# A two-layer recurrent network: the bias in PSUM columns of its own, and a VectorE sum over six terms

## The chip, the cores and the metric

The kernel runs on one NeuronCore of one Trainium2 chip. The metric is the device time of one execution in microseconds (us), lower is better. Each version is timed several times and the median is compared. One more execution is recorded by the hardware profiler; all rows of a trace come from such an execution.

## The reference

Two residual recurrent layers over x of shape (2, 2048, 512), that is batch B = 2, 2048 time steps, 512 features, all in fp32:

```
def layer(x, h0, Wx, Wh, b):                 # Wx, Wh: 512 x 512, b: 512
    xW = einsum('ntd,dh->nth', x, Wx) + b
    h = h0
    for t in range(2048):
        h = tanh(h @ Wh + xW[:, t]);  out[:, t] = h
    return out
x = x + layer(x, cond, L0_Wx, L0_Wh, L0_b)
x = x + layer(x, cond, L1_Wx, L1_Wh, L1_b)
```

## The kernel before, in words

**Numbers.** TensorE multiplies in fp16. Every fp32 operand is split in a high and a low fp16 part (S = 2), so each product becomes matmuls of the two weight parts with the two data parts. The weights are scaled by 4096 (WSCALE), and the tanh scales back. The data parts stand side by side in columns, the weight parts are added up in PSUM, and the sum over the two data columns is VectorE's.

**Tiles.** The 512 features are four blocks of 128 partitions (M = 4). Time goes in chunks of U = 16 steps, C = 128 chunks. Two halves (H = 2) of two blocks each are followed separately, so that the first half of a new state can be on its way while the second is still multiplied.

**The projection** (`project`, L428 to L442) makes x @ Wx + b for a whole chunk of one layer, in one PSUM bank (`xw_bank`). It begins with one bias matmul (L431): `b_part` holds the bias, in three fp16 parts on 12 of the 128 rows, and `b_select` is 4096 where a row belongs to a column, so one matmul with 128 moving columns puts the bias on the HI column of every (block, step, batch). It carries start=True, which opens the whole bank: what is written first after it overwrites, what is written again adds. The 32 matmuls of L437 (4 output blocks, 4 input blocks, 2 weight parts) follow, 64 moving columns each (16 steps, 2 data parts, 2 batch elements), all with start=False. A chunk's columns in the bank are ordered (m, u, s, b), GROUP = U * S * B = 64 to a block.

**The recurrent step** (`step` on TensorE, L444 to L464) makes h @ Wh in two other banks: 32 matmuls of 32 moving columns (L452). Of the 32 columns of `h_wide` only the first four are the state (2 parts, 2 batch elements); the others are zeros, written once (L336). TensorE waits for each half of the state (`h_ready`) and tells VectorE when each half of the product is complete (`z_ready`).

**The sum** (`total`, L387; instruction L389) is one tensor_reduce of VectorE to each half of a step: it adds four terms to each of its 4 results (2 blocks, 2 batch elements): the two data columns of h @ Wh and the two of the projection. `z_terms` (L99) writes these as one access pattern over both banks. ScalarE then takes the tanh three times: to fp16 as the state's high part (L309), to fp32 in PSUM (L311), from which VectorE subtracts the high part to get the low one (`remainder`, L395), and to fp32 for the result (L316). GpSimd makes the next layer's input (L221 to L228), adds the states to the output (L234) and splits x (L206, L208).

**The order.** There is no planner; the order of each engine's queue is written out. Layer 1 runs one chunk behind layer 0. TensorE runs: project(0), 16 steps of layer 0 alone (L470 to L473); project(0) for chunk 1 (L476); then a loop of 127 passes (L483): project(1), 16 pairs of steps that alternate between the layers (1,024 matmuls), project(0); at the end project(1) (L499) and 16 steps of layer 1 alone. So `project` is executed 2 + 2 * 127 + 1 = 257 times. In the alternating part each layer's sum, tanh and remainder run while TensorE multiplies for the other layer; in the two stretches with one layer alone TensorE waits for them.

**Waits at a projection.** TensorE waits for the split input (`x_ready`) and for the last sum that read the bank (`sum_ready`, h = 1), before the projection overwrites it. Before its first projection it also waits for `b_select` and for VectorE's split of the bias (`b_step`); before the loop it waits for layer 1's.

Of the kernel before, what the change touches and what calls it, by code (L numbers as in the profile page):

```python
# [5 lines left out]
def residual_rnn_pair(nc, x_t, cond_t, wx0, wh0, b0, wx1, wh1, b1, out_t):  # L6
# [12 lines left out]
    P = 128  # L19
    D = wx0.shape[0]  # L20
    M = D // P
    B = cond_t.shape[1] // M
    U = 16
    CW = M * U * B
    C = x_t.shape[1] // CW
    S = 2
    HI, LO = 0, 1
# [4 lines left out]
    V = 8  # L32
    PARTS = tuple(slice(u, u + 4) for u in range(0, U, 4))
    BANK = 512
    GROUP = U * S * B
    MH = M // H
    L = (0, 1)
    WSCALE = 4096.0
# [13 lines left out]
    with ExitStack() as ctx:  # L52
        def sb(name, shape, dt):
            return ctx.enter_context(nc.sbuf_tensor(name, shape, dt))
# [4 lines left out]
        def per_layer(make, name, *args):  # L59
            return [make(f"{name}{l}", *args) for l in L]  # L60
# [6 lines left out]
        w_part = {(kind, l): sb(f"w_part_{kind}{l}", [P, M, S, D], fp16) for l in L for kind in ("x", "h")}  # L67
# [3 lines left out]
        b_part = per_layer(sb, "b_part_", [P, P], fp16)  # L71
        b_select = sb("b_select", [P, M, U, B], fp16)
        x_part = per_layer(sb, "x_part_", [P, M, U, S, B], fp16)
# [7 lines left out]
        banks = ctx.enter_context(nc.psum_tensor("banks", [P, (H + 1) * len(L) * BANK], fp32))  # L81
# [8 lines left out]
        def z_bank(l, h):  # L90
            return (l * (H + 1) + H * h) * BANK

        def xw_bank(l):
            return (l * (H + 1) + 1) * BANK

        def xw_at(l, m):
            return xw_bank(l) + m * GROUP

        def z_terms(l, h, u):  # L99

            first, second = sorted((z_bank(l, h), xw_at(l, h * MH) + u * S * B))
            return bass.AP(banks, first, [[(H + 1) * len(L) * BANK, P], [GROUP, MH], [1, B],
                                         [second - first, 2], [B, S]])


        cond_loaded = sem("cond_loaded")
# [27 lines left out]
        def half(h):  # L134
            return slice(h * MH, (h + 1) * MH)
# [10 lines left out]
        def chunks_done(c):  # L146
            return (c + 1) * U

        def used(l, c, part):
            return (c + 1 + l) * U + (PARTS[part].start + 1)  # L150
# [4 lines left out]
        @block.sync  # L155
        def _(sp):
            def load_weights(kind, l, w, loaded):

                for h in range(H):
                    sp.dma_start(w_f32[kind, l][:, half(h), :],  # L160
                                 w[l].rearrange("(k p) n -> p k n", p=P)[:, half(h), :]).then_inc(loaded[l][h], 16)

            def load_bias(l):
                for part in range(BPARTS):
                    sp.dma_start(b_f32[l][32 * part:32 * part + M, :],
                                 bias[l].rearrange("(m p) -> m p", p=P)).then_inc(b_loaded[l], 16)

            load_weights("x", 0, wx, wx_loaded)
            sp.dma_start(X[:, 0:FIRST], x_t[:, 0:FIRST]).then_inc(x_first_loaded, 16)
            sp.wait_ge(zeroed, 1)  # L170
            load_bias(0)
            sp.dma_start(cond[:, :], cond_t).then_inc(cond_loaded, 16)
            load_weights("h", 0, wh, wh_loaded)
            load_bias(1)
            load_weights("x", 1, wx, wx_loaded)
            load_weights("h", 1, wh, wh_loaded)
            sp.dma_start(X[:, FIRST:], x_t[:, FIRST:]).then_inc(x_rest_loaded, 16)
            c = 0
            for n in STORES:

                sp.wait_ge(h_used[1][-1], used(1, c + n - 1, len(PARTS) - 1))
                sp.dma_start(out_t[:, c * CW:(c + n) * CW], X[:, c * CW:(c + n) * CW]).then_inc(stored, 16)
                c += n
            sp.wait_ge(stored, 16 * len(STORES))
# [146 lines left out]
        def _(dve):  # L331
# [55 lines left out]
            def total(l, h, u, now):  # L387
                dve.wait_ge(z_ready[l][h], now)
                nc.vector.tensor_reduce(z_sum[l][u % 2][:, half(h), :], z_terms(l, h, u), AX.XY,  # L389
                                        ALU.add).then_inc(sum_ready[l][h], 1)  # L390
# [34 lines left out]

        @block.tensor
        def _(pe):
            def project(l):  # L428

                into = banks[:, xw_bank(l):xw_bank(l) + M * GROUP]  # L430
                last = nc.tensor.matmul(into.rearrange("p (m u s b) -> p m u s b", m=M, u=U, s=S)[:, :, :, HI, :],  # L431
                                        b_part[l][:, :], b_select[:, :, :, :],
                                        start=True, stop=False, skip_group_check=True)
                for m in range(M):
                    for k in range(M):
                        for w in range(S):
                            last = nc.tensor.matmul(  # L437
                                banks[:, xw_at(l, m):xw_at(l, m) + GROUP],
                                w_part["x", l][:, k, w, m * P:(m + 1) * P],
                                x_part[l][:, k, :, :, :].rearrange("p u s b -> p (u s b)"),  # L440
                                start=False, stop=(m, k, w) == (M - 1, M - 1, S - 1), skip_group_check=True)
                last.then_inc(proj_done[l], 1)  # L442

            def step(l, n, odd):  # L444

                def multiply(hk, *blocks):

                    for m in blocks:
                        at = z_bank(l, m // MH) + m % MH * GROUP
                        for k in range(hk * MH, (hk + 1) * MH):  # L450
                            for w in range(S):
                                last = nc.tensor.matmul(  # L452
                                    banks[:, at:at + NW], w_part["h", l][:, k, w, m * P:(m + 1) * P],
                                    h_wide[l][odd][:, k, :], start=(hk, m % MH, k, w) == (0, 0, 0, 0),
                                    stop=(hk, m % MH, k, w) == (H - 1, MH - 1, M - 1, S - 1), skip_group_check=True)
                    return last


                pe.wait_ge(h_ready[l][0], n + 1)
                multiply(0, 0, 1, 2)  # L460
                pe.wait_ge(h_ready[l][1], n + 1)
                multiply(1, 0, 1).then_inc(z_ready[l][0], 1)
                multiply(0, 3)
                multiply(1, 2, 3).then_inc(z_ready[l][1], 1)  # L464

            pe.wait_ge(select_step, 1 + BPARTS)
            pe.wait_ge(b_step, B_STEPS)
            pe.wait_ge(wx_ready[0], M)
            pe.wait_ge(x_ready[0], chunks_done(0))
            project(0)  # L470
            pe.wait_ge(wh_ready[0], M)
            for t in range(U):
                step(0, t, t % 2)  # L473
            pe.wait_ge(x_ready[0], chunks_done(1))
            pe.wait_ge(sum_ready[0][-1], U)
            project(0)  # L476
            pe.wait_ge(b_step, 2 * B_STEPS)
            pe.wait_ge(wx_ready[1], M)
            pe.wait_ge(wh_ready[1], M)

            end = pe.alloc_register("end")

            with nc.Fori(1, C, engines=(mybir.EngineType.PE,)) as c:  # L483
                begin = pe.snap(c * U)
                pe.wait_ge(x_ready[1], chunks_done(c - 1))
                pe.wait_ge(sum_ready[1][-1], begin)
                project(1)
                pe.reg_mov(end, begin + U)
                with nc.Fori(begin, end, V, engines=(mybir.EngineType.PE,)) as n:
                    for v in range(V):  # L490
                        step(0, n + v, v % 2)
                        step(1, n + v, v % 2)
                pe.wait_ge(x_ready[0], chunks_done(c + 1))
                pe.wait_ge(sum_ready[0][-1], begin + U)
                project(0)

            pe.wait_ge(x_ready[1], chunks_done(C - 1))
            pe.wait_ge(sum_ready[1][-1], C * U)
            project(1)  # L499
            for u in range(U):  # L500
                step(1, C * U + u, u % 2)
# [27 lines left out]
```

## Time and profile before

| | |
|---|---|
| median of 3 runs | 3595.25 us (3593.8 to 3595.35) |
| the profiled execution | 3597.16 us, its span 3595.4 us |
| mean granted TensorE clock | 0.997 |
| PE (TensorE matmul) busy | 3561.8 us, 99% |
| ACT (ScalarE) busy | 2756.0 us, 77% |
| DVE (VectorE) busy | 2385.4 us, 66% |
| POOL (GpSimd) busy | 700.0 us, 19% |
| L452, recurrent matmuls | x131072, 128x32 |
| L437, projection matmuls | x8224, 128x64 |
| L431, bias matmuls | x257, 128x128 |

The span is the time between the first and the last instruction of the trace. Busy time is the union of an engine's instructions. Matmuls are pipelined, so the duration of one (176 ns for L452) is much longer than the distance from one to the next; distances are read from starts, or from the length of a piece of the chain of waits divided by its count. That chain is followed back from the last instruction to what released each one, and shows which work the end of the kernel hangs on. "PEld" is TensorE's weight load, which overlaps PE.

### The profile page before, as it was taken

Reading aid. Unit: us, or ns where it says so; the run is one execution under the profiler, and the core shown is the slowest. Engines: PE = TensorE matmul, PEld = TensorE weight load, DVE = VectorE, ACT = ScalarE, POOL = GpSimd, SP = SyncE. Lnnn points to the kernel's source line nnn. Section 1 sums busy time; section 2 is a strip of 40 time slices with the busy share of each in tenths; the row PEclk is TensorE's granted clock in tenths of the full one; section 3 lists DMA queues with packets and bytes.
Section 4 is the critical chain, followed back from the end, with each engine's and each line's share of the span. In section 5 each row is a group of like instructions: output and inputs, shape, how many; then the busy total and the mean of one; then the engine's idle time right before and its main releaser. Section 6 shows DMA issues by size and latency. Waiting matters only on the chain.

```text
span 3595.4 us, 332269 instructions
## 1 busy us (share of the span) xinstructions
PE 3561.8 (99%) x139553; PEld 3557.4 (99%) x139553; DVE 2385.4 (66%) x16425; ACT 2756.0 (77%) x20498; POOL 700.0 (19%) x2957
## 2 busy tenths in 40 slices
PE   7999999999999999999999999999999999999998
PEld 7999999999999999999999999999999999999998
DVE  6666666666666666666666666666666666666665
ACT  6777777777777777777777777777777777777776
POOL 2121112111211111111211121112111211121111
PEclk9999999999999999999999999999999999999998
DMA  3000000000000000000000000000000000000000
GB/s 142 0 0 0 0 0 0 0 0 0 23 0 0 0 0 0 0 0 0 0 23 0 0 0 0 0 0 0 0 0 23 0 0 0 0 12 0 6 3 4
DMA packets 3972, 21.26 MB, mean 6 GB/s; under 512 B 472, under 2 KB 1008, under 8 KB 3312
## 3 DMA queue, kind: packets, MB, share of 16 engines
q1 hardware_dynamic: 3952, 20.99, 1.4%
q8 instruction: 13, 0.21, 0.0%
q14 instruction: 7, 0.06, 0.0%
HBM read 12.60 MB, written 8.39 MB: 6 GB/s over the span
## 4 chain that ended last, share of the span: by engine, by line
PE 99%; DVE 1%; issue 0%; ACT 0%; DMA 0%; POOL 0%; SPq 0%; POOLq 0%; ACTq 0%
PE banks L452 91%; PE banks L437 7%; PE banks L431 1%; DVE z_sum L389 0%; DVE h_wide L395 0%; DMA w_f_x<-wx 0%; DVE w_part_h L359 0%; ACT h_wide L309 0%; DVE w_part_x L359 0%; DVE b_tmp L347 0%; ACT h_banks L311 0%; DVE b_rest L352 0%; DVE b_part L350 0%; ACT w_part_x L292 0%; SPq L160 0%
## 5 line engine op out<-in xcount | busy, mean ns | idle before, releaser
L452 PE MATMUL banks<-h_wide,w_part_h 128*128 128x32 f16 x131072 | 3310.4, 176 | 17.9 <-DVE h_wide L395 13.3
L452 PEld LDWEIGHTS banks<-h_wide,w_part_h 128*128 128x128 f16 x131072 | 3296.6, 96 | 22.0 <-DVE h_wide L395 16.4
L309 ACT ACTIVATE h_wide<-z_sum 128x4 f16<-128x4 f32 x8192 | 1694.2, 207 | 830.6 <-DVE z_sum L389 310.6
L389 DVE TENSOR_REDUCE z_sum<-banks 128x4 f32<-128x16 f32 x8192 | 1426.4, 174 | 1051.0 <-PE banks L452 324.8
L395 DVE TENSOR_TENSOR h_wide<-h_banks,h_wide 128x4 f16<-128x4 f32 x8193 | 1281.7, 156 | 151.2 <-ACT h_banks L311 4.1
L311 ACT ACTIVATE h_banks<-z_sum 128x4 f32<-128x4 f32 x8192 | 1295.2, 158 | 0.0
L316 ACT ACTIVATE h_chunk<-z_sum 128x8 f32<-128x8 f32 x4096 | 792.6, 194 | 0.0
L221 POOL TENSOR_TENSOR x_part<-x_next,h_chunk 128x32 f16<-128x32 f32 x512 | 128.9, 252 | 2675.9 <-ACT h_chunk L316 2675.9
L437 PE MATMUL banks<-x_part,w_part_x 128*128 128x64 f16 x8224 | 278.6, 193 | 0.0
L437 PEld LDWEIGHTS banks<-x_part,w_part_x 128*128 128x128 f16 x8224 | 265.7, 98 | 0.0
L234 POOL TENSOR_TENSOR X<-X,h_chunk 128x32 f32 (+1 forms) x512 | 128.1, 250 | 78.5 <-ACT h_chunk L316 25.1
L226 POOL TENSOR_TENSOR x_part<-x_sum,x_part 128x32 f16<-128x32 f32 x512 | 128.7, 251 | 74.0
L223 POOL TENSOR_TENSOR x_sum<-x_next,h_chunk 128x32 f32<-128x32 f32 x512 | 128.5, 251 | 0.0
L228 POOL COPY X<-x_sum 128x32 f32 (+1 forms) x512 | 106.9, 209 | 0.1
L431 PE MATMUL banks<-b_select,b_part 128*128 128x128 f16 x257 | 55.8, 217 | 11.8 <-DVE b_part L350 9.9
L208 POOL TENSOR_TENSOR x_part<-X,x_part 128x128 f16<-128x128 f16 (+1 forms) x128 | 58.7, 459 | 23.8 <-POOL x_part L206 23.8
L206 POOL CAST x_part<-X 128x128 f16 (+1 forms) x128 | 37.3, 291 | 38.1 <-issue 31.1
L214 POOL COPY x_next<-X 128x128 f32 (+1 forms) x128 | 37.0, 289 | 1.1 <-PE banks L437 1.0
L431 PEld LDWEIGHTS banks<-b_select,b_part 128*128 128x128 f16 x257 | 24.7, 96 | 11.9 <-issue 10.3
L359 DVE SCALAR_TENSOR_TENSOR w_part_x<-w_f_x,w_part_x 128x512 f16<-128x512 f32 x8 | 5.4, 696 | 3.4 <-ACT w_part_x L292 3.3
L292 ACT ACTIVATE w_part_x<-w_f_x 128x512 f16<-128x512 f32 x8 | 4.8, 617 | 2.4 <-DMA w_f_x<-wx 2.4
L292 ACT ACTIVATE w_part_h<-w_f_h 128x512 f16<-128x512 f32 x8 | 4.8, 617 | 2.4 <-DMA w_f_h<-wh 2.3
(19 smaller groups left out, 15.2 us busy)
## 6 DMA issues: line engine op xcount, KB each, us to landing
X<-x_t SPq DMA_DIRECT2D x1, 8064.0 KB, 28.2
out_t<-X SPq DMA_DIRECT2D x3, 2048.0 KB, 7.6
w_f_x<-wx SPq DMA_DIRECT2D x4, 512.0 KB, 5.1
w_f_h<-wh SPq DMA_DIRECT2D x4, 512.0 KB, 6.9
out_t<-X SPq DMA_DIRECT2D x1, 1024.0 KB, 4.4
out_t<-X SPq DMA_DIRECT2D x1, 512.0 KB, 2.8
out_t<-X SPq DMA_DIRECT2D x1, 256.0 KB, 2.0
X<-x_t SPq DMA_DIRECT2D x1, 128.0 KB, 5.0
```

What stands on the lines that cost most here:

```text
L221: nc.gpsimd.tensor_tensor(x_part[1][:, :, now, HI, :], x_next[:, :, now, :], h_chunk[0][:, :, now, :], ALU.add).then_inc(x1_sums, 1)
L223: nc.gpsimd.tensor_tensor(x_sum[:, :, now, :], x_next[:, :, now, :], h_chunk[0][:, :, now, :], ALU.add).then_inc(x1_sums, 1)
L226: nc.gpsimd.tensor_tensor(x_part[1][:, :, now, LO, :], x_sum[:, :, now, :], x_part[1][:, :, now, HI, :], ALU.subtract).then_inc(x_ready[1] ...
L234: nc.gpsimd.tensor_tensor(chunk(c)[:, :, now, :], chunk(c)[:, :, now, :], h_chunk[1][:, :, now, :], ALU.add).then_inc(h_used[1][part], U)
L309: nc.scalar.activation(h_part[l][(u + 1) % 2][:, half(h), HI, :], z[:, half(h), :], ACT.Tanh, scale=1.0 / WSCALE)
L311: nc.scalar.activation(h_out(l, h), z[:, half(h), :], ACT.Tanh, scale=1.0 / WSCALE).then_inc(tanh_done[l][h], 1)
L316: nc.scalar.activation(h_chunk[l][:, :, u, :], z[:, :, :], ACT.Tanh, scale=1.0 / WSCALE).then_inc(h_stored[l], 1)
L389: nc.vector.tensor_reduce(z_sum[l][u % 2][:, half(h), :], z_terms(l, h, u), AX.XY, ALU.add).then_inc(sum_ready[l][h], 1)
L395: nc.vector.tensor_tensor(part[:, half(h), LO, :], h_out(l, h), part[:, half(h), HI, :], ALU.subtract).then_inc(h_ready[l][h], 1)
L431: last = nc.tensor.matmul(into.rearrange("p (m u s b) -> p m u s b", m=M, u=U, s=S)[:, :, :, HI, :], b_part[l][:, :], b_select[:, :, :, :] ...
L437: last = nc.tensor.matmul(banks[:, xw_at(l, m):xw_at(l, m) + GROUP], w_part["x", l][:, k, w, m * P:(m + 1) * P], x_part[l][:, k, :, :, :]. ...
L452: last = nc.tensor.matmul(banks[:, at:at + NW], w_part["h", l][:, k, w, m * P:(m + 1) * P], h_wide[l][odd][:, k, :], start=(hk, m % MH, k, ...
```

## The change

GROUP becomes U * TERMS * B = 96 columns to a block, with TERMS = 3: a step has HI, LO and bias columns, two of each. The four blocks fill 384 of the bank's 512 columns. The bias matmul leaves `project` and becomes `place_bias(l)`, called once for each layer: it writes the bias columns, and no later matmul writes them. The 32 projection matmuls write the HI and LO columns alone, 16 runs of 4 adjacent columns with 2 left out between them, where they wrote 64 adjacent ones; the first of the 32 now carries start=True. VectorE's sum takes 6 terms to a result. On the side of the projection these are HI, LO and bias; on the side of h @ Wh the third pair of columns is the product of zero columns of `h_wide`. The blocks of h @ Wh stand 96 columns apart in their banks, not 64.

```diff
-    GROUP = U * S * B
+    TERMS = S + 1
+    GROUP = U * TERMS * B
...
+        def xw_terms(l):
+
+            return banks[:, xw_bank(l):xw_bank(l) + M * GROUP].rearrange("p (m u s b) -> p m u s b",
+                                                                         m=M, u=U, s=TERMS)
+
         def z_terms(l, h, u):
 
-            first, second = sorted((z_bank(l, h), xw_at(l, h * MH) + u * S * B))
+
+            first, second = sorted((z_bank(l, h), xw_at(l, h * MH) + u * TERMS * B))
             return bass.AP(banks, first, [[(H + 1) * len(L) * BANK, P], [GROUP, MH], [1, B],
-                                         [second - first, 2], [B, S]])
+                                         [second - first, 2], [B, TERMS]])
...
+            def place_bias(l):
+                nc.tensor.matmul(xw_terms(l)[:, :, :, S, :], b_part[l][:, :], b_select[:, :, :, :],
+                                 start=True, stop=True, skip_group_check=True)
+
             def project(l):
 
-                into = banks[:, xw_bank(l):xw_bank(l) + M * GROUP]
-                last = nc.tensor.matmul(into.rearrange("p (m u s b) -> p m u s b", m=M, u=U, s=S)[:, :, :, HI, :],
-                                        b_part[l][:, :], b_select[:, :, :, :],
-                                        start=True, stop=False, skip_group_check=True)
                 for m in range(M):
                     for k in range(M):
                         for w in range(S):
                             last = nc.tensor.matmul(
-                                banks[:, xw_at(l, m):xw_at(l, m) + GROUP],
-                                w_part["x", l][:, k, w, m * P:(m + 1) * P],
-                                x_part[l][:, k, :, :, :].rearrange("p u s b -> p (u s b)"),
-                                start=False, stop=(m, k, w) == (M - 1, M - 1, S - 1), skip_group_check=True)
+                                xw_terms(l)[:, m, :, 0:S, :], w_part["x", l][:, k, w, m * P:(m + 1) * P],
+                                x_part[l][:, k, :, :, :], start=(m, k, w) == (0, 0, 0), stop=(m, k, w) == (M - 1, M - 1, S - 1), skip_group_check=True)
                 last.then_inc(proj_done[l], 1)
...
             pe.wait_ge(b_step, B_STEPS)
+            place_bias(0)
             pe.wait_ge(wx_ready[0], M)
             pe.wait_ge(x_ready[0], chunks_done(0))
             project(0)
...
             project(0)
             pe.wait_ge(b_step, 2 * B_STEPS)
+            place_bias(1)
             pe.wait_ge(wx_ready[1], M)
             pe.wait_ge(wh_ready[1], M)
```

## Rows read from the trace of the kernel before

**Rows 1.** The page: the chain that ended last, shares of the span by line.
```profile
PE banks L452 91%; PE banks L437 7%; PE banks L431 1%; DVE z_sum L389 0%; DVE h_wide L395 0%; DMA w_f_x<-wx 0%; DVE w_part_h L359 0%; ACT h_wide L309 0%; DVE w_part_x L359 0%; DVE b_tmp L347 0%; ACT h_banks L311 0%; DVE b_rest L352 0%; DVE b_part L350 0%; ACT w_part_x L292 0%; SPq L160 0%
```

**Rows 2.** The chain, one chunk in order of time: start us, us, what.
```profile
1013.27 0.12 PE banks L431
1013.39 0.93 PE banks L437 x32
1014.32 0.12 PE banks L431
1014.45 0.93 PE banks L437 x32
1015.38 25.63 PE banks L452 x1024
```

**Rows 3.** Windows: busy of PE, PEld, DVE, ACT, POOL; clock, DMA share, GB/s.
```profile
75.00:3537.00 3462.00, 3462.00 (x136107) 3462.00 (x136104) 2312.25 (x15991) 2679.83 (x19988) 676.21 (x2864) 1.00 0.01 2
3580.00:3592.00 12.00, 8.29 (x256) 7.45 (x256) 5.38 (x33) 5.50 (x43) 0.50 (x2) 0.50 0.01 3
```

**Rows 4.** Timeline of PE, the two projections: start us, us, engine, line, operation.
```profile
1013.17 0.22 PE L431 MATMUL banks<-b_select,b_part 128*128 128x128 f16 x1
1013.23 1.09 PE L437 MATMUL banks<-x_part,w_part_x 128*128 128x64 f16 x32
1014.23 0.22 PE L431 MATMUL banks<-b_select,b_part 128*128 128x128 f16 x1
1014.28 1.09 PE L437 MATMUL banks<-x_part,w_part_x 128*128 128x64 f16 x32
```

**Rows 5.** Timeline of all engines, the last steps before a projection.
```profile
1012.21 0.17 DVE L389 TENSOR_REDUCE z_sum<-banks 128x4 f32<-128x16 f32 x1
...
1012.72 0.16 DVE L395 TENSOR_TENSOR h_wide<-h_banks,h_wide 128x4 f16<-128x4 f32 x1
...
1013.10 0.15 DVE L395 TENSOR_TENSOR h_wide<-h_banks,h_wide 128x4 f16<-128x4 f32 x1
1013.14 0.10 PEld L431 LDWEIGHTS banks<-b_select,b_part 128*128 128x128 f16 x1
...
1013.18 0.21 PEld L437 LDWEIGHTS banks<-x_part,w_part_x 128*128 128x128 f16 x4
```

**Rows 6.** Groups of instructions by form: count | busy us, mean ns | idle before.
```profile
L389 DVE TENSOR_REDUCE z_sum<-banks 128x4 f32<-128x16 f32 x8192 | 1426.4, 174 | 1051.0 <-PE banks L452 324.8
L395 DVE TENSOR_TENSOR h_wide<-h_banks,h_wide 128x4 f16<-128x4 f32 x8193 | 1281.7, 156 | 151.2 <-ACT h_banks L311 4.1
L352 DVE TENSOR_TENSOR b_rest<-b_rest,b_tmp 128x128 f32<-128x128 f32 x2 | 0.6, 292 | 0.1
```

**Rows 7.** The chain, one step of layer 1 alone, near the end.
```profile
3575.57 1.05 PE banks L452 x32
...
3576.65 0.17 DVE z_sum L389
...
3576.84 0.17 DVE h_wide L395
...
3577.06 1.05 PE banks L452 x32
```

**Rows 8.** Timeline of PE, the first three projections.
```profile
9.89 0.27 PE L431 MATMUL banks<-b_select,b_part 128*128 128x128 f16 x1 [9.89 <-DVE b_part L350]
9.95 1.91 PE L437 MATMUL banks<-x_part,w_part_x 128*128 128x64 f16 x32
12.37 0.80 PE L452 MATMUL banks<-h_wide,w_part_h 128*128 128x32 f16 x23 [0.51 <-DVE w_part_h L359]
40.41 0.26 PE L431 MATMUL banks<-b_select,b_part 128*128 128x128 f16 x1 [0.36 <-DVE z_sum L389]
40.47 1.91 PE L437 MATMUL banks<-x_part,w_part_x 128*128 128x64 f16 x32
42.19 0.29 PE L431 MATMUL banks<-b_select,b_part 128*128 128x128 f16 x1
```

## The prediction

> **What bounds the kernel now.** I read the shares of the chain first. The reader is to see that matmuls make up nearly all of it: L452 91%, L437 7%, L431 1% [rows 1]. Next the windows: from 75 to 3537 us, PE is busy in all of the 3462.00 us, the granted clock is 1.00 (2.4 GHz), and the other three are idle for a good part [rows 3]. So in the loop TensorE never waits, and only what changes the number or the spacing of its matmuls can move the time. Third, the chain in order of time: a pass of the loop is 25.63 us of recurrent matmuls and two projections of 0.12 + 0.93 us each, 27.73 us in all [rows 2]; 127 passes are 3522 us. In the rest one layer runs alone and TensorE waits for the engines behind it.
>
> **The bias matmul in the loop.** It goes from every projection. Its price is the distance from its start to the next matmul's: 1013.17 to 1013.23 and 1014.23 to 1014.28, so 0.06 and 0.05, and I take 0.055 us [rows 4]. The 0.12 us that the chain gives to it holds more, 0.065 us in which TensorE takes up the waits ahead of a projection [rows 2]. Those waits stay and move to the first projection matmul; its weights lay ready in time, since their load started at 1013.18, one hundredth behind the bias matmul itself [rows 4, 5]. I count nothing of the 0.065 as gained.
>
> How many go: there are 257 now and 2 after. The first execution saves nothing: VectorE's split of the bias releases it at 9.89, and the recurrence behind it waits until 12.37 for the split of the hidden weights [rows 8]. Between its projection and that there are 0.51 us of idle time, so it doesn't matter where the bias stands. The second projection runs at about half the pace: its 32 matmuls and the bias take 40.41 to 42.19, 1.78 us, where those in the loop take 1.06 (1013.17 to 1014.23) [rows 4, 8]; I read that as the lower clock, 1.2 GHz. It loses the distance from 40.41 to 40.47, 0.06 us, perhaps 0.11 by twice the fast one; I take 0.07. The third (layer 1's first, at 42.19) only exchanges its bias matmul for `place_bias(1)`. What remains is 254 projections at the full clock, 253 in the loop and the last one of layer 1: 254 x 0.055 = 13.97 us. Together 14.04 us. With the bounds of the reading, 0.05 and 0.06, it is 12.8 to 15.3.
>
> **The projection matmuls.** They have the same 64 moving columns, so I take their distance as it is: 0.93 / 32 = 0.029 us [rows 2]. What is new is that the output has 2 columns left out after every 4. The trace has no accumulating matmul with a gapped output. The nearest row is the bias matmul itself: it writes 2 columns and leaves out 2, and its 128 columns take 0.055 us, 0.43 ns to a column, where the gapless matmuls take 0.029 / 64, 0.45 ns [rows 2, 4]. So gaps cost nothing there, and that is the value that I take. From below, nothing can be gained: the columns are the same number, and at 2.4 GHz 64 columns alone are 0.0267. From above, the farthest rows are those of a stream at half this rate: at the low clock 32 of them take (1.78 - 0.07) / 32 = 0.053 us [rows 8]. This end is a rival below.
>
> The Trainium skill (PSUM — Partial Sum Buffer, Specifications (TRN2)) says that PSUM is accessed in lines of 8 bytes and that any access pattern with gaps slows matmuls significantly. By this rule the 0.029 us would grow at all 8,224 projection matmuls, and the change would lose; by the row, it wins. I go with the row, which has gaps of the same size (8 bytes) at the same place; but that matmul overwrites where these add, so the rule keeps a chance.
>
> start=True on the first of them and not on the bias is a flag of an instruction that is there anyway: nothing. The waits of GpSimd for `proj_done` come 0.055 us earlier to each projection, and GpSimd is idle for four fifths of the time [rows 3]: nothing. No transfer moves, and no queue of SyncE or GpSimd has anything added.
>
> **VectorE's sum** reads 24 elements to a partition, not 16. The sum of 16 takes 174 ns, a subtraction of 4 takes 156: 18 ns for 12 elements, 1.5 ns each; the subtraction of 128 takes 292, so (292 - 156) / 124 = 1.1 ns each [rows 6]. Eight more are 9 to 12 ns; I take 9. The ends are 0 (it can't become faster by reading more) and, if the whole duration grew with the elements, 174 x 8 / 16 = 87 ns.
>
> In the loop this lies beside TensorE. How much cover there is: layer 0's sum begins at 1012.21, and what it leads to, the remainder of the first half, ends at 1012.72 + 0.16 = 1012.88. The matmuls that would need it, had no projection come, would start where the bias's weight load did, at 1013.14: 0.26 us of room. The second half's remainder ends at 1013.10 + 0.15 = 1013.25 and is needed 12 matmuls of 0.025 us into the step (25.63 / 1024), at 1013.44: 0.19 us [rows 2, 5]. VectorE is in order, so up to two longer sums stand ahead of a remainder, 18 ns. Both ends, 9 and even 87 ns, stay below 0.19 for one sum; two of 87 would just use it up. In the loop I count nothing.
>
> Where a layer runs alone the sum is on the path. A step there is 32 matmuls, the second half's sum (0.17), then the first half's remainder (0.17) which stands behind it on VectorE, and the next matmuls: 1.49 us, and one sum to a step [rows 7]. The granted clock there is 0.50 [rows 3], VectorE's part doesn't hang on it. There are 16 such steps at the start and 16 at the end: 32 x 0.009 = 0.29 us (at 87 ns: 2.8).
>
> **Sum.** Against the profiled execution: 3597.16 - 14.04 + 0.29 = 3583.4 us; its span is 1.8 us less than that execution's time. It is 1.9 us above the median of the runs, so the median after is 3595.25 - 13.75 = 3581.5 us, 0.38% faster. In the trace a pass of the loop should be 27.73 - 0.11 = 27.62 us.
>
> **Rivals.** (a) Gaps cost where the matmul adds. For it: the cited rule, and that no row shows an adding matmul with gaps. Against: the bias row. The price at the slow end is 0.053 - 0.029 = 0.024 us for each of 8,192 projection matmuls: +197 us, so 3581.5 + 197 = 3778 us. It decides from small sizes on: 13.75 / 8192 = 1.7 ns to a matmul cancels the gain, and one column time (1 / 2.4 = 0.42 ns) to each of 16 runs is 6.7 ns, +55 us, 3636 us. This is the mechanism on the other side. 7%.
>
> (b) The bias matmul covers something of the same length: the weights of the first projection matmul, or the taking up of waits and the loop's jump, come late, and the matmul starts where it did. Then only the sum's cost is left: 3595.5 us. Against it: the next weight load starts 0.01 us behind the bias matmul, so it had not been late [rows 5]. 4%, with halves of it inside my range.
>
> (c) The waits' 0.065 us goes too, since it belonged to the bias's own weights: 254 x 0.12 = 30.5 us, 3565 us. Nothing in the rows says so, and the waits remain in the code. 2%.
>
> (d) The sum grows far more than by its elements (by over 0.19 us), and TensorE begins to wait for VectorE. At 0.20 us above now it would cost the 32 lone steps 6.4 us and the loop 0.01 us or more at each of 4,064 half-pairs (2 layers x 2,032 steps), which is 41 us: about 3629 us. Against: 1.1 to 1.5 ns an element [rows 6]. 1%.
>
> **Numbers.** The forecast has 86%, the rivals 14%. Its own range is from the bias's 15.3 us with no cost of the sum, 3580.0, to 12.8 us with 2.8 us of cost, 3585.3; the three runs before lie 1.6 us apart, so I widen the lower end to 3579.0, and give 3579.0 to 3585.5. It leaves out the rivals and a little of its own case, under 2 in 10. A measurement of this kernel can tell about 0.2%, 7.2 us, from no change. Faster by more than that (below 3588.1): forecast and (c), 88%. Within it: (b), 4%. Slower: (a) and (d), 8%.
>
> **What would show it.** In the trace after: two L431 matmuls in all; pieces of L437 x32 in the chain that are still 0.93 us (more refutes the step on gaps); a distance of 27.62 us between passes; a piece of about 0.065 us ahead of them, as waits or as part of the first matmul (0.12 means (b), none means (c)); the mean of L389 at 183 to 186 ns; PE busy without a break from 75 us on (idle time behind L395 means (d)); steps of one layer alone of 1.49 to 1.50 us. I am wrong if the distance of the projection matmuls moves by more than 1 ns, or if the whole distance between passes is not within 27.60 to 27.65.

## The result

| | before | changed |
|---|---|---|
| median, first comparison (6 runs each) | 3593.97 us (3592.07 to 3595.35) | 3579.24 us (3578.06 to 3580.07) |
| ratio, 95% interval | | 0.9961 [0.9951, 0.9971] |
| median, second comparison (27 and 5 runs) | 3595.04 us (3591.23 to 3596.76) | 3579.49 us (3578.98 to 3580.38) |
| ratio, 95% interval | | 0.9958 [0.9945, 0.9972] |
| profiled execution, its span | 3597.16, 3595.4 us | 3578.78, 3577.0 us |

The change makes the kernel 14.7 us faster in the first comparison and 15.6 us in the second, 0.4%. The forecast was 13.75 us faster, 3581.5 us; both medians lie in the stated range, 0.2 and 0.5 us above its lower end.

One pass of the loop in the chain of waits of the changed kernel (start us, us, what), which answers to [rows 2]:

```profile
1035.21 1.96 PE banks L444 x64
1037.17 25.63 PE banks L457 x1024
1062.80 1.95 PE banks L444 x64
```

L444 is what was L437, L457 what was L452, L436 what was L431. The 64 projection matmuls of both layers now follow each other without a bias between them. A pass is 1.96 + 25.63 = 27.59 us, where it was 27.73. Read from the starts of the matmuls, most passes are 27.58 us (117 of 125). The recurrent part has the same length to a hundredth.

Groups of the changed kernel by form (line, engine, operation, shapes, count | busy us, mean ns | idle before), which answer to [rows 6]:

```profile
L457 PE MATMUL banks<-h_wide,w_part_h 128*128 128x32 f16 x131072 | 3310.1, 176 | 17.5 <-DVE h_wide L402 13.6 <-issue 3.1 <-DVE w_part_h L366 0.5
...
L396 DVE TENSOR_REDUCE z_sum<-banks 128x4 f32<-128x24 f32 x8192 | 1494.8, 182 | 953.1 <-PE banks L457 303.3
...
L444 PE MATMUL banks<-x_part,w_part_x 128*128 128x64 f16 x8224 | 272.4, 193 | 1.9 <-POOLq L289 1.5 <-DVE z_sum L396 0.4
```

The sum has 24 elements and takes 182 ns, 8 more. The projection matmul shows 193 ns, as before: the gaps in its output left no mark. Windows of the changed kernel (PE, PEld, DVE, ACT, POOL busy, clock, DMA), which answer to [rows 3]:

```profile
75.00:3517.00 3442.00, 3442.00 (x135774) 3440.86 (x135771) 2384.45 (x15980) 2677.61 (x19975) 676.41 (x2864) 1.00 0.01 2
...
3560.00:3573.00 13.00, 9.26 (x288) 8.38 (x288) 5.89 (x35) 5.64 (x44) 0.50 (x2) 0.50 0.01 3
```

TensorE is still busy without a break through the loop, at the full clock, and at 0.50 of it in the steps of the last layer alone. A step there, in the changed kernel's chain (1.49 to 1.50 us from start to start), answers to [rows 7]:

```profile
3557.09 1.05 PE banks L457 x32
...
3558.17 0.18 DVE z_sum L396
...
3558.37 0.17 DVE h_wide L402
...
3558.59 1.05 PE banks L457 x32
```

### The profile page after: what moved, and what is told of

Read it like the earlier page. It is cut to its first block, busy times and chain, and to the rows that moved or that the text cites. A ratio compares the mean times of both kernels' runs of the same rounds, so it can differ in the third digit from the quotient of the medians.

```text
span 3577.0 us, 331759 instructions
## 1 busy us (share of the span) xinstructions
PE 3544.0 (99%) x139298; PEld 3538.6 (99%) x139298; DVE 2461.0 (69%) x16425; ACT 2755.5 (77%) x20498; POOL 700.7 (20%) x2957
## 4 chain that ended last, share of the span: by engine, by line
PE 99%; DVE 1%; issue 0%; ACT 0%; DMA 0%; POOL 0%; SPq 0%; POOLq 0%; ACTq 0%
PE banks L457 92%; PE banks L444 7%; DVE z_sum L396 0%; DVE h_wide L402 0%; DMA w_f_x<-wx 0%; DVE w_part_h L366 0%; ACT h_wide L316 0%; DVE w_part_x L366 0%; ACT h_banks L318 0%; DVE b_tmp L354 0%; DVE b_rest L359 0%; DVE b_part L357 0%; ACT w_part_x L299 0%; SPq L167 0%; POOLq L53 0%
## 5 line engine op out<-in xcount | busy, mean ns | idle before, releaser
L457 PE MATMUL banks<-h_wide,w_part_h 128*128 128x32 f16 x131072 | 3310.1, 176 | 17.5 <-DVE h_wide L402 13.6
L457 PEld LDWEIGHTS banks<-h_wide,w_part_h 128*128 128x128 f16 x131072 | 3296.5, 96 | 21.5 <-DVE h_wide L402 16.7
L396 DVE TENSOR_REDUCE z_sum<-banks 128x4 f32<-128x24 f32 x8192 | 1494.8, 182 | 953.1 <-PE banks L457 303.3
L444 PE MATMUL banks<-x_part,w_part_x 128*128 128x64 f16 x8224 | 272.4, 193 | 1.9 <-POOLq L289 1.5
L444 PEld LDWEIGHTS banks<-x_part,w_part_x 128*128 128x128 f16 x8224 | 259.3, 98 | 3.2 <-POOLq L289 1.6
L436 PE MATMUL banks<-b_select,b_part 128*128 128x128 f16 x2 | 0.6, 278 | 9.7 <-DVE b_part L357 9.7
L436 PEld LDWEIGHTS banks<-b_select,b_part 128*128 128x128 f16 x2 | 0.2, 118 | 9.6 <-issue 9.6
```

What stands on the lines that cost most here:

```text
L444: last = nc.tensor.matmul(xw_terms(l)[:, m, :, 0:S, :], w_part["x", l][:, k, w, m * P:(m + 1) * P], x_part[l][:, k, :, :, :], start=(m, k, ...
L457: last = nc.tensor.matmul(banks[:, at:at + NW], w_part["h", l][:, k, w, m * P:(m + 1) * P], h_wide[l][odd][:, k, :], start=(hk, m % MH, k, ...
```

## The experiments

Edits are against the changed kernel unless it says "kernel before". Ratios are against the kernel before, on the same chip.

### The change once more

> The changed kernel once more, on another chip maybe. My theory: the gain is the bias matmul's 0.055 us in 254 projections (14.0 us), less 0.3 us for the longer sum, and what the first comparison showed beyond it (14.7 us, and 18.4 between the two profiled executions) is a gap ahead of the projections that is 0.035 us in some passes and 0.081 in others, by chance of the execution. Then the ratio is 0.9962 give or take 0.0003. Rival: the change takes that 0.046 us away for good: ratio 0.9950, and no gap of 0.081 in this trace.

Measured: 3579.49 us, ratio 0.9958 [0.9945, 0.9972]. The two theories, 0.9962 and 0.9950, both lie in the interval. No distance of 0.081 us stands ahead of layer 0's projections in this trace, as the rival has it, but 13 joints are longer by the same 0.046 us at another place (ahead of layer 1's). So the longer joints are neither gone for good nor where they were; the table under "The longer joints" takes this up.

### The gaps alone

```diff
(kernel before)
+    TERMS = S + 1
-    GROUP = U * S * B
+    GROUP = U * TERMS * B
...
-                                banks[:, xw_at(l, m):xw_at(l, m) + GROUP],
+                                into.rearrange("p (m u s b) -> p m u s b", m=M, u=U, s=TERMS)[:, m, :, 0:S, :],
```

> Only the layout: the projection's matmuls write 16 runs of 4 columns with 2 left out, and the bias matmul stays in every projection (onto the HI columns, as before); the sum takes four terms. My theory: gaps cost nothing, so 0.93 us for 32 matmuls and the time of before, ratio 1.0000 within 0.0006. Rival: gaps slow an adding matmul and something else hid that in the change; then over 1 ns to each of 8,224, more than 8 us, ratio 1.002 or more.

Measured: 3593.55 us, ratio 0.9996 [0.9987, 1.0005]. Its chain:

```profile
1012.28 0.08 PE banks L432
1012.36 0.93 PE banks L438 x32
1013.29 0.12 PE banks L432
1013.41 0.93 PE banks L438 x32
1014.35 25.63 PE banks L453 x1024
```

32 adding matmuls with gapped output are 0.93 us, the same as the gapless ones [rows 2]. So rival (a) of the prediction has no part in the change.

### The bias matmul in every projection again

```diff
             def project(l):
+                place_bias(l)
...
-                                x_part[l][:, k, :, :, :], start=(m, k, w) == (0, 0, 0), ...
+                                x_part[l][:, k, :, :, :], start=False, ...
...
-            place_bias(0)
...
-            place_bias(1)
```

> The whole change but for one thing: the bias matmul is executed in every projection again, into its own columns; the sum takes six terms. My theory: the gain is the repeated matmul's alone, so it is all given back: before plus 0.3 us for the sum, ratio 1.0001 within 0.0006, a pass 0.110 us longer than in the changed kernel at the same gaps. Rival: part of the gain is from the layout or the sum; ratio below 0.999.

Measured: 3594.55 us, ratio 0.9998 [0.9989, 1.0007]. The layout and the six-term sum are those of the changed kernel, and the whole gain is gone: 15.1 us more than the changed kernel on the same chip. The distance from the bias matmul's start to the next is 0.055 us in 252 of the 257 cases of this trace, and in 252 of 257 of the kernel before. The repeated matmul is the gain. The start flag went back to the bias matmul with it, so the flag has no run of its own; but passes without a longer joint (see below) are 27.69 us here and 27.58 in the changed kernel, which is two distances of 0.055 us and leaves the flag nothing.

### The sum over four terms

```diff
-                                         [second - first, 2], [B, TERMS]])
+                                         [second - first, 2], [B, S]])
```

This leaves the bias out of the result.

> The changed kernel with the sum over four terms (the bias is placed but not added). My theory: VectorE's sum is covered in the loop, and on the path in the 32 lone steps alone, at 8 to 9 ns each (L396 from 182 back to 174 ns): 0.3 us less than the changed kernel, lone steps of 1.483 us, not 1.492, passes of the same length; ratio 0.9961. Rival: the longer sum costs in the loop too; then 8 ns to each of 4,064 steps, 33 us: ratio 0.987.

Measured: 3587.82 us (3581.3 to 3590.97), ratio 0.9981 [0.9972, 0.999]. Neither theory holds: with less work it was 8.3 us slower than the changed kernel in the same comparison, though TensorE's program is the same. L396 did fall to 175 ns. A second timing was to tell whether this is chance:

> The sum over four terms once more, since its first timing (3587.8 us, 3581.3 to 3591.0) was 8 us above the changed kernel's with the same TensorE program, and its recorded execution, the fastest, had 57 distances of 0.097 or 0.145 us at jumps, where the changed kernel's had 7 and 13. If those longer joints are chance, set by how the engines' timing falls, the spread comes again, 3580 to 3591, and the recorded execution's time and its number of longer joints fit (0.046 us each). If the first timing was a disturbance of that job, it is 3579.0 us and narrow.

Measured: 3580.13 us (3578.68 to 3582.31), ratio 0.9958 [0.9944, 0.9972]. So the sum of four isn't slower as such, and not faster either: its five times spread over 3.6 us, more than the "narrow" of one theory and less than the 11 of the other. Its recorded execution, 3582.31 us, has 74 longer joints. (The first one had 62 at the two jumps, not 57, and 64 in all.) Most passes are 27.58 us in both traces, as with six terms, so the longer sum costs nothing in the loop.

### The sum over eight terms

```diff
-    TERMS = S + 1
+    TERMS = S + 2
...
             def place_bias(l):
+                nc.tensor.matmul(xw_terms(l)[:, :, :, S + 1, :], zero_part[:, :], b_select[:, :, :, :],
+                                 start=True, stop=True, skip_group_check=True)
```

> The changed kernel with a fourth pair of columns, zeros written once: 32 elements to a sum. My theory: the sum takes 191 ns (174, 182, 191 for 16, 24, 32), and the time is 0.3 us over the changed kernel's, 3579.8, if nothing else moves: ratio 0.996. If the longer joints hang on the sum's length, the time differs by several us from that, and the joints in the trace say where.

Measured: 3578.80 us, ratio 0.9953 [0.994, 0.9967].

```profile
L398 DVE TENSOR_REDUCE z_sum<-banks 128x4 f32<-128x32 f32 x8192 | 1571.8, 192 | 883.0 <-PE banks L461 284.3
```

The sum takes 175, 182, 192 ns for 16, 24, 32 elements, about 1.1 ns to an element, and the time doesn't follow it: in the loop the longer sum is covered, and 0.3 us in the lone steps are under what the times can tell. The traces do tell it. From start to start, the last 11 steps of layer 1 alone take 1.483 to 1.487 us in the mean with four terms (the kernel before, the gaps alone, both runs of the sum of four), 1.491 to 1.494 with six (six traces), and 1.500 with eight. Eight more elements put about 7 ns on a lone step, where 9 were forecast.

### Every second column

```diff
(kernel before)
-    GROUP = U * S * B
+    GROUP = 2 * U * S * B
...
-                                         [second - first, 2], [B, S]])
+                                         [second - first, 2], [2 * B, S]])
...
-                                banks[:, xw_at(l, m):xw_at(l, m) + GROUP],
+                                banks[:, xw_at(l, m):xw_at(l, m) + GROUP:2],
...
-                    banks[:, at:at + NW], w_part["h", l][:, k, w, m * P:(m + 1) * P],
+                    banks[:, at:at + 2 * NW:2], w_part["h", l][:, k, w, m * P:(m + 1) * P],
```

The bias matmul's output and the sum's steps are doubled in the same way.

> The kernel before, with every matmul (L437, L431, L452) writing every second column of PSUM: no two written fp32 adjacent, a far stronger dose of gaps than the change has. If gaps are free for an adding matmul whatever their size: 0.93 us for 32 projection matmuls, 25.63 us for 1,024 recurrent ones, ratio 1.000. If a line of 8 bytes is what counts and a half-used line costs one more column time, 64 columns take 128 column times, 0.053 us: 0.024 more to each of 8,224 (197 us) and, if 32 columns become 64, 0.004 more to each of 131,072 (524 us): ratio 1.05 to 1.20. This tells whether the change was safe because gaps don't matter or because its runs of 4 fill whole lines.

Measured: 4350.31 us, ratio 1.2105 [1.2086, 1.2123]. Its chain:

```profile
1016.61 0.11 PE banks L431
1016.72 1.79 PE banks L437 x32
1018.51 0.11 PE banks L431
1018.62 1.79 PE banks L437 x32
1020.40 29.87 PE banks L452 x1024
```

A projection matmul now takes 1.79 / 32 = 0.056 us, not 0.029, and a recurrent one 29.87 / 1024 = 0.0292, not 0.0250. Here the gaps cost what rival (a) feared, and more than the price that I had taken from the rows at half the pace: 27 ns each, where I had 24.

### Runs that begin at an odd column

```diff
         def xw_bank(l):
-            return (l * (H + 1) + 1) * BANK
+            return (l * (H + 1) + 1) * BANK + 1
```

> The changed kernel with both projection banks' columns moved up by one fp32. The runs of 4 now begin in the middle of a pair, so each touches 3 aligned pairs, not 2. If what counts is aligned pairs written (as every-second-column writes, at 2 column times each, suggest): the 64 columns touch 48 pairs, 96 column times or 0.0425 us to a matmul, 0.013 more to each of 8,224, 110 us: ratio 1.027. If each pair of neighbours in the order of writing counts, wherever it starts: nothing, ratio 0.996.

Measured: 3681.64 us, ratio 1.024 [1.0225, 1.0256], 102 us over the changed kernel. The same runs of 4, the same gaps of 2, one fp32 further:

```profile
1007.74 2.79 PE banks L444 x64
1010.52 25.63 PE banks L457 x1024
1036.15 2.74 PE banks L444 x64
```

64 of them are 2.74 us, where they were 1.95. From start to start one takes 0.0425 us, the value that the first theory gave. 8,224 times 13.3 ns would be 109 us. The whole is 102 since the joint ahead of layer 1's projection, 0.10 us in the changed kernel, is gone in this trace: the distance there is 0.0425 us, that of any other projection matmul. In the trace of "every second column" all three joints are gone: 0.056 us there, 0.029 at the inner jump.

The three kernels fit one rule. At 2.4 GHz the distances are 70 cycles (0.0292 us) for 64 columns in 32 aligned pairs, 102 (0.0425) for 64 columns that touch 48, and 134 (0.0558) for 64 that touch 64: 2 cycles to each aligned pair of fp32, and 6 on top. The recurrent matmul with 32 half-used pairs goes to 70 cycles by the same count. The Trainium skill (VectorE: DVE Perf Modes, The TRN2 errata) gives a matmul as the larger of 60 and 6 + columns in cycles; the trace agrees, with 60 (0.0250 us) for 32 columns and 70 for 64. The Trainium skill also says (Advanced Engine Details and Errata, PSUM Cachelines) that every two consecutive elements should stand together; these runs agree and add that the pair must be an aligned one. Its broader sentence in the same place, that any access pattern with gaps slows matmuls significantly, is not what these runs show: the measurement decides, and gaps between whole aligned pairs cost nothing in the changed kernel.

### A fill ahead of every sum

```diff
             def total(l, h, u, now):
                 dve.wait_ge(z_ready[l][h], now)
+                nc.vector.memset(fill[l][h][u % 2][:, :], 0.0)
```

with 64 fp32 columns in one kernel and 256 in another; the tensors `fill` are read by nobody.

> The changed kernel with a fill of 64 fp32 columns on VectorE ahead of every sum (some 0.07 to 0.11 us later each). It sizes the cover that I put at 0.19 us. My theory: in the loop nothing (passes of 27.58 to 27.67 us), in the 32 lone steps 0.07 to 0.11 each, 2 to 4 us: ratio to before 0.9968. Rival: VectorE's queue is nearer to its limit than the cover says; then over 0.05 us to a step in the loop too, 100 us or more.

Measured: 3582.84 us, ratio 0.997 [0.9958, 0.9982]. That is the number I expected, but not for my reason. A lone step in its chain ("issue" is time in which the profile shows no wait):

```profile
3561.59 1.05 PE banks L459 x32
3562.64 0.07 issue
3562.71 0.11 DVE fill L397
3562.82 0.04 DVE z_sum L398
```

The fill takes 0.11 us and the sum adds only 0.04 behind it (its rows show a mean of 120 ns, not 182). The sum ends 0.22 us after the matmuls; in the changed kernel it is 0.21. The lone steps are 1.500 us in the mean, against 1.493, so this fill's dose was 0.007 us and not 0.07 to 0.11: 0.2 us in all 32. The 3 us are elsewhere. The recorded execution, at 3580.08 us the fastest of six, has 35 longer joints, which are 1.6 us; what makes the others slower was not recorded.

> The same with 256 columns, 0.25 to 0.3 us ahead of every sum: over the cover of 0.19 us. VectorE then has 4 x (0.28 + 0.18 + 0.16) = 2.5 us of work to a pair of steps of 1.60 us, so it is the bound: about 2.0 to 2.5 us to a pair, a pass of 34 to 41 us, ratio 1.2 to 1.5. It shows what the trace looks like when the sum is what TensorE waits for; if passes stay at 27.6 us my reading of the cover is wrong.

Measured: 4056.52 us, ratio 1.1287 [1.1269, 1.1304]. Timeline in its loop:

```profile
1999.88 0.27 DVE L397 MEMSET fill<- 128x256 f32 x1
...
2000.25 0.27 DVE L397 MEMSET fill<- 128x256 f32 x1
...
2000.44 0.12 DVE L398 TENSOR_REDUCE z_sum<-banks 128x4 f32<-128x24 f32 x1
...
2000.80 0.27 DVE L397 MEMSET fill<- 128x256 f32 x1
```

From fill to fill it is 0.37 and 0.55 us, so a pair of steps, with four of them, takes 1.84 us where TensorE needs 1.60. This is what a loop bound by VectorE and what it waits for looks like; VectorE is busy for 82% of it, where it was 69%. I had said 2.0 to 2.5 by adding up durations. Instructions of VectorE that follow each other overlap in the rows (the sum at 2000.44 starts before the fill at 2000.25 ends), so the sum of durations overstates. The cover of 0.19 us in the prediction is not sized by either kernel: one dose was too small, and the other, 0.21 us to a lone step, came ahead of all four sums of a pair and makes VectorE's whole sequence the bound.

### One inner pass instead of two

```diff
-    V = 8
+    V = 16
```

> The changed kernel with V = 16: the inner loop's body is all 16 pairs of steps, so its jump in the middle of a pass goes. Distances at the joints of a pass are now 0.036 (into the steps), 0.051 (the inner jump), 0.035 (into layer 0's projection) and 0.100 us (the outer jump, into layer 1's), where a matmul alone is 0.025 or 0.029; some are 0.046 longer by chance. My theory: the inner jump's 0.026 us goes in 127 passes, 3.3 us: 3576.2 us, ratio 0.995. Rival: a body of twice the instructions is no longer kept near the engine, and TensorE waits for its instructions: slower by tens of us.

Measured: 4999.39 us, ratio 1.3907 [1.3886, 1.3928]: the rival, far beyond "tens of us". The queue of instruction loads (packets, MB, share of 16 engines):

```profile
q8 instruction: 1403, 22.99, 2.1%
```

A part of its chain, layer 0's projection and then layer 1's:

```profile
1038.25 1.05 PE banks L444 x32
1039.30 4.23 issue
1043.53 1.49 PE banks L444 x25
1045.02 1.28 issue
1046.30 0.53 PE banks L444 x7
```

And its loop in the windows (columns as in [rows 3]):

```profile
75.00:4900.00 4825.00, 3749.22 (x134998) 3625.24 (x134998) 2354.97 (x15876) 2659.39 (x19844) 683.07 (x2853) 0.88 0.02 6
```

Instructions are loaded 22.99 MB (0.21 MB in the kernel before), anew in every pass. TensorE stands still for 4.23 us at the outer jump, ahead of layer 1's projection, and for 1.28 us within it; shorter stops, 0.1 to 0.7 us, stand among the steps. Besides, the granted clock is 0.88 in the mean, as it falls to 0.50 for a stretch of 7 to 14 us in nearly every pass; the 25 projection matmuls behind the long stop are 0.060 us apart, twice the 0.029 of the changed kernel. TensorE is idle for 22% of the loop, some 1,080 us, so the stops are the larger part of the loss, and the lower clock has to account for much of the rest. The loop now holds 2 x (1,024 + 64) = 2,176 weight loads and matmuls; with V = 8 it is 1,152.

The Trainium skill (Runtime: NRT & Kernel Launch, Instruction fetch mechanics) gives TensorE room for 2048 instructions and says that a taken jump whose target is not in the two pages held waits for a load. This case's traces agree with the room: no loads in the loop at 1,152, loads at 2,176. Two pages would be 512 instructions by the same section (256 to a page), and the jump back over 1,152 loaded nothing; there the measurement decides.

### The jump ahead of a step

```diff
+            pe.wait_ge(x_ready[1], chunks_done(0))
+            pe.wait_ge(sum_ready[1][-1], U)
+            project(1)
             with nc.Fori(1, C, engines=(mybir.EngineType.PE,)) as c:
                 begin = pe.snap(c * U)
-                pe.wait_ge(x_ready[1], chunks_done(c - 1))
-                pe.wait_ge(sum_ready[1][-1], begin)
-                project(1)
...
                 project(0)
+                pe.wait_ge(x_ready[1], chunks_done(c))
+                pe.wait_ge(sum_ready[1][-1], begin + U)
+                project(1)
```

> The changed kernel with the loop turned: layer 1's projection at the end of a pass, its first execution ahead of the loop, so that the outer jump and its register work stand ahead of a step and not ahead of a projection's two waits. Those joints are 0.100 (jump, registers, two waits) and 0.036 us (into the steps). My theory: two waits alone are 0.035, jump and registers into a step some 0.07, so a pass is 0.03 us shorter, 3 to 4 us in all: 3576 us, ratio 0.995. Rival: it only moves, 3579.4 us.

Measured: 3602.49 us, ratio 1.002 [1.0011, 1.0029], 23 us over the changed kernel; both theories missed. A part of its chain:

```profile
1013.78 1.96 PE banks L444 x64
1015.73 0.04 issue
1015.78 25.81 PE banks L457 x1024
```

The distance from the last projection matmul to the first of a step is now 0.207 us in the mean of 123 passes (0.029 in the changed kernel), and the one into layer 1's projection falls from 0.103 in the mean to 0.074: 0.04 in 38 of the passes and 0.09 in the other 85. Net 0.149 us to a pass, 19 of the 23 us. The rest is smaller distances of the same kind: the joint ahead of layer 0's projection is a longer one in 38 passes (0.013 us in the mean), and the inner jump and two matmuls behind a joint come 0.005 to 0.010 us later. A pass is 27.773 us in the mean where it was 27.585, 24 us in 127 passes. The likely reason, which no run isolates, is that the jump and the registers are now followed at once by the inner loop's own start, so that the costs add up.

### The longer joints

The place where TensorE jumps or takes up two waits (a joint) has two lengths, 0.046 us apart: 0.035 or 0.081 ahead of layer 0's projection, 0.100 or 0.145 ahead of layer 1's, 0.051 or 0.097 at the inner jump. In the chain of the kernel before, both lengths of the joint ahead of layer 0's projection are seen: 0.08 us for L431 at 3537.10, and 0.12 at 1013.27 in [rows 2]. (The 0.12 at 3510.41 is the other joint, ahead of layer 1's projection, and has its shorter length there.)

```profile
3510.41 0.12 PE banks L431
3510.53 0.93 PE banks L437 x32
3511.47 25.63 PE banks L452 x1024
3537.10 0.08 PE banks L431
3537.17 0.93 PE banks L437 x32
```

Counted from the starts of the matmuls between 75 and 3505 us of each recorded execution, with that execution's own time:

```
kernel                       longer joints   time us    less 0.046 us each
before                            95         3597.16        3592.8
gaps alone                        61         3595.99        3593.2
bias matmul every time            41         3594.95        3593.1
changed                            7         3578.78        3578.5
changed, again                    13         3579.03        3578.4
sum of four                       64         3581.30        3578.4
sum of four, again                74         3582.31        3578.9
fill of 64                        35         3580.08        3578.5
sum of eight                       0         3579.45        3579.4
```

The last column falls in two groups, 3592.8 to 3593.2 with the repeated bias matmul and 3578.4 to 3579.4 without. The kernel before and the changed one are 14.3 to 14.4 us apart in it. So much of the scatter among these recorded executions, and 4.0 of the 18.4 us between the two profiled ones, is joints. It isn't all of the scatter: the kernel before has run in 3591.2 us, under its 3592.8 without longer joints, and the recorded execution of the sum of eight, with none, is the slowest of five, 2.0 us above the fastest.

Not in the table are the runs at odd columns, with 60 longer joints in 120 passes, and the turned loop, with 169 distances of its three joints that are longer by the same amount.

What sets them is open. They differ between executions of a kernel, between kernels with the same TensorE program (the sum of four and the fill of 64 have many, the sum of six few), and they change their place. Whether the change itself makes them rarer is open too: the changed kernel's traces have 7 and 13, the three with the repeated matmul 41 to 95, but two of the changed kernel's TensorE program have 64 and 74. That the first timing of the sum of four, 3587.8 us, was joints too is likely and not shown: only its fastest execution was recorded.

## Why the prediction was right, point by point

- **The bound.** Right: TensorE's matmuls set the loop, and all that moved the time by more than its scatter was their number, their spacing or what stops them.
- **254 bias matmuls at 0.055 us.** Right. Putting them back took the gain back, and the distance is 0.055 us in 252 of 257 cases.
- **The 0.065 us beside it stays.** Right that it stays, and incomplete in what it is. Ahead of layer 1's projection it is the outer jump and its registers as well as the waits; and ahead of layer 0's I took the 0.12 us of the chain as fixed, where it is 0.08 or 0.12 in the kernel before. The changed kernel's first joint is 0.035 us in all its passes. This is where a pass moved 0.14 to 0.15 us instead of 0.11, outside of the 27.60 to 27.65 that I had set as my own test: it is 27.58 in most passes, so by its own sign this step failed. The predicted 27.62 was derived from a pass that held a longer joint; from one with the shorter one, 27.69, it is 27.58.
- **The gaps.** Right for this layout, and by the right row: the bias matmul wrote pairs, and the change writes pairs of pairs, both aligned. What I left unsaid is that alignment carries it. One column's shift would have turned 15 us of gain into 86 us of loss.
- **VectorE's sum.** Eight elements cost 8 ns (9 were forecast). The cover in the loop holds for 16 to 32 elements; its size wasn't measured. In the lone steps the sum is on the path as forecast: 1.483 us before and 1.494 after in the mean of 11 steps. The total of 0.3 us is too small to be told from the times.
- **The first three projections.** They can't be told apart from the opening's own scatter: the second projection began 1.2 us earlier in the profiled execution of the changed kernel, 0.85 of it because one stop at about 34 us took 1.31 us, not 2.16. From there to the loop's first recurrent matmul it is 3.59 us before and 3.35 after. That is 0.24 us where I had counted 0.07, but the matmuls quicken to their full pace at another point of the stretch, so it isn't the bias alone. That the pace there is the lower clock is not borne out: the profile gives a granted clock of 1.00 for 40 to 44 us in both kernels.
- **The rivals.** (a) is out by the gaps alone, for this layout. (b), that the bias matmul covers something of its length, and (c), that the time beside it goes too, are out by the passes: with joints of the same length they are 0.110 us shorter, which is two times 0.055. (d), a sum that grows far more than by its elements, is out by its 182 ns.
- **The size.** 13.75 us were forecast, 14.7 and 15.6 measured, 14.3 to 14.4 after taking the longer joints out of the two recorded executions. The joints had no term in the sum; that the medians still came to lie in the range is in part luck, as up to 4 us hang on how many of them an execution has. The 0.6 us left between 13.75 and 14.35 lie outside of the loop's ordinary passes and aren't placed.

## What to carry to other kernels

A constant that every tile adds through TensorE can stand in PSUM columns of its own and be written once, if the engine that reads the tile has room for the extra terms: here 0.055 us on the bound engine against 8 ns on one with room. Lay out PSUM so that each matmul writes whole aligned pairs of fp32; gaps between pairs are free, half-used pairs cost as much as whole ones. Before a loop body grows or its jumps move, look at the joints and at the instruction queue: two innocent-looking steps here cost 40% and 0.6% over the changed kernel.

## What the runs showed of the hardware that I had not expected

- A jump or a pair of waits on TensorE has two lengths, 0.046 us apart, in one and the same program; the longer one was there 0 to 95 times in the executions of the table, which is up to 4.4 us.
- The same jump and register work costs 0.07 us ahead of a projection's waits (0.100 against 0.029) and 0.18 us ahead of a step (0.207 against 0.029).
- The 0.10 us ahead of layer 1's projection are gone when the projection's matmuls are slower: the distance is 0.0425 us with matmuls of 0.0425, and 0.056 with matmuls of 0.056.
- A matmul's pace follows the aligned pairs of fp32 that it writes: 70, 102 and 134 cycles for 64 columns that touch 32, 48 and 64 of them.
- A VectorE instruction right behind another adds less than its own duration: 0.04 us for a sum of 0.18 behind a fill of 0.11.
- Going from 1,152 to 2,176 weight loads and matmuls in TensorE's loop brought 22.8 MB of instruction loads, a granted clock of 0.88 in the mean, and 1,420 us.
